# Bilinear contexts: one fp32 product or three products of rounded parts

### What is the reference?

```python
for l in range(L):                                   # L = 2, H = 384, 128 nodes, 64 graphs
    m_left  = einsum('bsh,oh->bso', h, W_left[l])
    m_right = einsum('bsh,oh->bso', h, W_right[l])
    u_left  = einsum('bih,bjh->bij', h, m_left) / temper
    u_right = einsum('bih,bjh->bij', h, m_right) / temper
    u = u_left*adj_tri + u_left*diag_mask + u_right*swapaxes(adj_tri, 1, 2)
    delta = exp(u) * adj
    attention = delta / (sum(delta, axis=2, keepdims=True) + 1e-10)
    h_lin = einsum('bsh,oh->bso', h, W_lin[l]) + b_lin[l]
    ctx = matmul(attention, h_lin)
    h = relu(layer_norm(ctx, ln_a[l], ln_b[l]))
```

### Which lines change?

ScalarE writes the transposed masked exponents rounded, and VectorE subtracts them from PSUM for a low part. VectorE's sum of value and bias stays in fp32; ScalarE copies it to a rounded high part, and GpSimd subtracts for the low part. The parts lie in the buffer of the mixed high parts, so that ScalarE's copies wait for the scores. Each context is three matmuls of these parts.

```diff
-            deltaT = sb("deltaT", [P, GROUP, NODES], stack=one_kind)
+            deltaT = [sb(f"deltaT_{part}", [P, GROUP, NODES], F32R, stack=one_kind) for part in ("high", "low")]
...
+        def value_part(part, g):
+
+            whole = mixed[:, 0, :, :, :, :].rearrange("p c g s n -> p (c g s n)")
+            return whole[:, (part * GROUP + g) * FEATS:(part * GROUP + g + 1) * FEATS]
...
-                    pe.wait_ge(value_ready, nth(b, 0))
+                    pe.wait_ge(value_summed, nth(b, 0))
...
-                pe.matmul(score_bank[g % 2][:, 0:FEATS], deltaT[:, g, :], value[:, g, :], start=True, stop=True)\
-                    .then_inc(context_in_psum, 1)
+                product(pe, score_bank[g % 2][:, 0:FEATS], [part[:, g, :] for part in deltaT], [value_part(part, g) for part in (0, 1)],
+                        start=True, stop=True).then_inc(context_in_psum, 1)
...
-                act.activation(deltaT[:, :, :], mix_bank[1][:, :].rearrange("p (g n) -> p g n", g=GROUP), ACT.Copy)\
-                   .then_inc(deltaT_ready, 1)
+                act.activation(deltaT[0][:, :, :], mix_bank[1][:, :].rearrange("p (g n) -> p g n", g=GROUP), ACT.Copy)\
+                   .then_inc(deltaT_high_ready, 1)
+
+            def take_value_high(t, g):
+                act.wait_ge(value_summed, nth(t - FIRST_B, g))
+                act.wait_ge(b_scores_done, (t - FIRST_B + 1) * PAIRS)
+                act.activation(value_part(0, g), value[:, g, :], ACT.Copy).then_inc(value_high_ready, 1)
...
                 if fresh(t + 1):
                     pre_norm(t + 1, (0, 1))
+                take_value_high(t, 0)
                 take_hT_high(t + 1, 0)
                 take_hT_high(t + 1, 1)
+                take_value_high(t, 1)
                 if fresh(t + 1):
                     pre_norm(t + 1, (2, 3))
+                take_value_high(t, 2)
                 take_deltaT(t)
+                take_value_high(t, 3)
                 take_hT_high(t + 1, 2)
                 take_hT_high(t + 1, 3)
...
-                   .then_inc(value_ready, 1)
+                   .then_inc(value_summed, 1)
+
+            def take_deltaT_low(t):
+                dve.wait_ge(deltaT_high_ready, t - FIRST_B + 1)
+                dve.tensor_tensor(deltaT[1][:, :, :], mix_bank[1][:, :].rearrange("p (g n) -> p g n", g=GROUP),
+                                  deltaT[0][:, :, :].bitcast(F32), ALU.subtract).then_inc(deltaT_ready, 1)
...
+                take_value(t, 3)
+                take_deltaT_low(t)
                 find_b_scales(t)
                 if t == FIRST_B + 1:
                     split_low(t // HALVES + 1, MATS - 1)
-                take_value(t, 3)
                 take_hT_low(t + 1, 2)
                 take_hT_low(t + 1, 3)
...
+            def split_value_low(t, g):
+                pool.wait_ge(value_high_ready, nth(t - FIRST_B, g))
+                pool.tensor_tensor(value_part(1, g), value[:, g, :], value_part(0, g).bitcast(F32), ALU.subtract)\
+                    .then_inc(value_ready, 1)
+
             def bilinear(t):
                 if fresh(t + 1):
-                    for pair in range(PAIRS):
-                        pre_rstd_of(t + 1, pair)
+                    pre_rstd_of(t + 1, 0)
+                split_value_low(t, 0)
+                if fresh(t + 1):
+                    pre_rstd_of(t + 1, 1)
+                for g in range(1, GROUP):
+                    split_value_low(t, g)
                 std_of(t, 0)
                 std_of(t, 1)
```

More of the change, by code:

```diff
@@ L232, in build @@
         mix_in_psum, mix_high_ready, mix_ready = sem("mix_in_psum"), sem("mix_high_ready"), sem("mix_ready")
-        value_in_psum, value_ready = sem("value_in_psum"), sem("value_ready")
+        value_in_psum, value_summed, value_high_ready, value_ready = (
+            sem("value_in_psum"), sem("value_summed"), sem("value_high_ready"), sem("value_ready"))
         b_scores_done, u_sides_done, u_done, b_exp_done = (
@@ L237, in build @@
             sem("b_delta_done"), sem("b_denom_done"), sem("b_r_done"), sem("b_r2_done"))
-        b_dT_in_psum, deltaT_ready, context_in_psum, context_ready = (
-            sem("b_dT_in_psum"), sem("deltaT_ready"), sem("context_in_psum"), sem("context_ready"))
+        b_dT_in_psum, deltaT_high_ready, deltaT_ready, context_in_psum, context_ready = (
+            sem("b_dT_in_psum"), sem("deltaT_high_ready"), sem("deltaT_ready"), sem("context_in_psum"), sem("context_ready"))
         b_stats_done, b_mv_done, b_var_done, std_done, std_eps_done, b_inv_done, b_rstd_done = (
```

### What does the profiler show before the change?

One profiled execution on the slowest core, in us unless ns is written; L12 is line 12 of the kernel. 1 busy time (PEld: TensorE's weight loads), 2 busy tenths in 40 slices (PEclk: granted clock), 3 DMA queues, 4 the chain that ended last, 5 costly groups with the idle time before them and its releaser, 6 DMA issues.

```text
span 371.3 us, 6521 instructions; the slowest of 8 cores (370.1 to 371.3 us)
## 1 busy us (share of the span) xinstructions
PE 364.2 (98%) x2240; PEld 324.5 (87%) x2240; DVE 296.2 (80%) x974; ACT 163.7 (44%) x365; POOL 120.0 (32%) x203
## 2 busy tenths in 40 slices
PE   6999999999999999999999999999999999999996
PEld 5898898898898898897898888888888888889996
DVE  4889899999978778899679699698699976446663
ACT  2433344252260342354456314344317369567780
POOL 3200860763660852951860000000010263012121
PEclk9999999999999999999999999999999999999997
DMA  7998901000103002200020004100000000000101
GB/s 176 312 264 278 217 17 50 16 0 14 52 2 100 29 1 65 64 0 2 2 65 0 1 7 142 45 2 0 2 0 1 2 0 3 2 22 23 45 28 59
DMA packets 9616, 19.55 MB, mean 53 GB/s; under 512 B 1648, under 2 KB 6640, under 8 KB 9456
## 3 DMA queue, kind: packets, MB, share of 16 engines
q1 hardware_dynamic: 9584, 19.14, 18.0%
HBM read 17.57 MB, written 1.57 MB: 52 GB/s over the span
## 4 chain that ended last, share of the span: by engine, by line
PE 95%; DMA 2%; DVE 1%; SPq 0%; ACT 0%; issue 0%; DVEq 0%
PE bank L119 22%; PE bank L121 21%; PE bank L120 21%; PE bank L651 6%; PE bank L364 4%; PE bank L428 4%; PE bank L429 4%; PE bank L550 3%; PE bank L634 3%; PE bank L402 2%; PE bank L620 2%; DMA raw_weights<-in_weights 2%; PE bank L419 1%; PE bank L412 1%; PE bank L541 0%; DVE mixed L1125 0%
## 5 line engine op out<-in xcount | busy, mean ns | idle before, releaser
L119 PE MATMUL bank<-weights_high,hT 128*128 128x384 f32 x288 | 101.1, 351 | 0.9 <-POOL weights_low L1466 0.8
L121 PE MATMUL bank<-weights_high,hT 128*128 128x384 f32 x288 | 96.7, 336 | 0.0
L120 PE MATMUL bank<-weights_low,hT 128*128 128x384 f32 x288 | 96.4, 335 | 0.0
L119 PEld LDWEIGHTS bank<-weights_high,hT 128*128 128x128 f32 x288 | 54.2, 188 | 2.6 <-DVE hT L935 0.9
L120 PEld LDWEIGHTS bank<-weights_low,hT 128*128 128x128 f32 x288 | 54.2, 188 | 0.9
L121 PEld LDWEIGHTS bank<-weights_high,hT 128*128 128x128 f32 x288 | 54.0, 188 | 0.0
L955 DVE TENSOR_TENSOR proj<-bank,directed_bias 128x384 f32<-128x384 f32 x72 | 39.0, 552 | 10.6 <-PE bank L121 10.4
L119 PE MATMUL bank<-hT,weights_high 128*128 128x512 f32 x108 | 44.2, 409 | 0.0
L121 PE MATMUL bank<-hT,weights_low 128*128 128x512 f32 x108 | 42.2, 391 | 0.0
L120 PE MATMUL bank<-hT,weights_high 128*128 128x512 f32 x108 | 42.1, 389 | 0.0
L730 ACT ACTIVATE h<-h,shift,rstd 128x384 f32<-128x384 f32 x24 | 17.0, 707 | 47.1 <-POOL shift L1376 47.0
(11 more groups left out here) (127 smaller groups left out, 745.5 us busy)
## 6 DMA issues: line engine op xcount, KB each, us to landing
raw_weights<-in_weights SPq DMA_DIRECT2D x17, 576.0 KB, 5.7
out<-features SPq DMA_DIRECT2D x8, 192.0 KB, 1.9
directed_bias<-in_directed_bias SPq DMA_DIRECT2D x1, 1152.0 KB, 17.7
features<-in_x SPq DMA_DIRECT2D x4, 192.0 KB, 3.9
features<-in_x SPq DMA_DIRECT2D x1, 768.0 KB, 12.0
raw_weights<-in_weights SPq DMA_DIRECT2D x3, 192.0 KB, 6.2
directed_bias<-in_directed_bias SPq DMA_DIRECT2D x3, 192.0 KB, 8.2
directed_gamma<-in_directed_gamma SPq DMA_DIRECT2D x1, 576.0 KB, 9.7
```

Of the source, the lines that this page charges most:

```text
L119: pe.matmul(out, left[0], right[0], start=start, stop=False)
L120: pe.matmul(out, left[0], right[1], start=False, stop=False)
L121: return pe.matmul(out, left[1], right[0], start=False, stop=stop)
```

### How long did it take before?

| | before |
|---|---|
| time, median of 3 | 374.35 us |
| profiled execution, its own time | 373.04 us |
| its span, slowest core | 371.3 us (370.1 to 371.3) |
| PE busy | 364.2 us (98%) |
| VectorE busy | 296.2 us (80%) |
| ScalarE busy | 163.7 us (44%) |
| GpSimd busy | 120.0 us (32%) |
| chain of waits, PE's share | 95% |
| context matmuls (L550), 32 records | 12.2 us busy |
| ScalarE copy 128x384 from PSUM (L710) | 486 ns |
| ScalarE norm of one graph (L705) | 702 ns |
| granted TensorE clock from 167 to 289 us | 1.00 |

### What did the forecast say?

TensorE was taken to bound the kernel, its chain of waits 95% PE. The terms summed as 374.35 + 2 x 2.7 + 2 x 0.25 = 380.2 us; predicted 380 us, range 376.5 to 383 us.

### Faster or slower?

The edit cost 2.3% of the run time.

| | before | after |
|---|---|---|
| time, median | 374.18 us (373.17 to 375.61, 4 runs) | 382.77 us (381.79 to 384.62, 4 runs) |
| ratio, with its 95% interval | | 1.0234 (1.0199 to 1.0269) |
| profiled execution, its own time | 373.04 us | 381.79 us |
| spans of the cores | 370.1 to 371.3 us | 377.4 to 380.0 us |

A forecast was written before the change was run, and what follows sets the result against it.

The forecast's parts named there:

- The direction: Whole kernel: slower by over 1%, chance 0.78; within 1% 0.18; faster by over 1% 0.04.
- the largest term: Two bilinear steps with a fresh normalisation: contexts start about 3.15 us late and end about 2.7 us late, 2 x 2.7.
- a saving that did not come: Contexts of each bilinear step: three rounded products replace each fp32 one, 4 x 0.13 = 0.5 us saved a step.
- the loss in the two other steps: Two bilinear steps without a fresh normalisation: contexts start 0.75 us later, saving near 0.5 us, about 0.25 us lost each.
- the clock: Gap ahead of the contexts: clock was granted in full before; the gap may cost a little more, no size given.
- The chain that was forecast: Fresh-normalisation steps: GpSimd's first low part delays the second power, then shift, values, ScalarE's norms and exponents' copy (about 203.9 us).

### Why was the prediction right in direction and short in size?

Forecast were 380 us, within 376.5 to 383; measured were 382.77 us, 8.6 us of loss where 5.9 were summed. The direction and the largest term came out by the mechanism that was forecast. Three smaller terms missed, all towards too little loss: a saving that did not come, the loss in the two other steps, and the clock. So the sum came out short, and the range held the time by 0.2 us only.

The main cause of the measured outcome is GpSimd's subtraction for the low parts of the values, above all the first one in the two bilinear steps whose next step has a fresh normalisation (the first and the last of the four). In GpSimd's fixed order it stands ahead of the second power. So that power, the shift that VectorE makes of it, the values behind the shift, ScalarE's norms and its copy of the exponents come late, and TensorE waits. With GpSimd's subtractions left out (the contexts are then of other numbers) the kernel took 377.25 us: of 8.6 us of loss 3.5 stayed, and the subtractions are the other 5.1. A second effect lies behind the order: with the two powers put first and nothing else changed, the kernel still took 382.17 us, because the subtraction then ran beside the shift and stretched it from 0.15 to 0.96 us. With the powers first and the first subtraction also held back until ScalarE had copied the second value, all four subtractions kept, it took 378.56 us: 4.8 us of loss stayed, and some 3.8 came back.

Step by step:

- *The contexts start 3.15 us late in the two steps with a fresh normalisation behind them, 0.75 us in the others.* Right: 2.95 and 2.85, and 0.73 twice. The chain that was forecast is the one in the trace. On a core whose step begins 0.18 us later than before, the second power ended at 200.53 us (200.25 forecast), the copy of value 1 at 201.74 (201.5), the copy of the exponents at 203.83 (203.9), their low part at 204.56 (204.65). The shift took 0.16 us there, so that the orders on the engines account for the late start with no operation stretched. What the account lacked is the contention between the two engines, which takes the order's place once the order is mended: with only the two powers put first, the start came forward by 0.65 and 0.2 us, of the 1.45 and 0.98 that holding the split back gave.
- *Three rounded products keep about 0.5 us a step, by the rotation of two banks with ScalarE's copies.* Wrong. From the first context to the next product it took 2.61 us before and 2.61 us after, at the full clock. The third context waits for ScalarE's copy of the first: it started 206.10 - 204.62 = 1.48 us after the first, where two triples at 0.52 us each would be 1.04. TensorE's saving turned into a wait. This is read from the timeline; no run changed the banks.
- *The two other steps lose 0.25 us each.* Wrong in size: 0.73 + (3.41 - 2.66) = 1.48 us in the first and 0.67 us in the second. In both the missing saving of 0.5 us is part of it. In the first a weight split of VectorE also stands between the denominators and the transposed parts that the mixing waits for, and the denominators took 0.88 us beside GpSimd (0.16 before). With GpSimd's subtractions left out they took 0.16 us, and that step lost 0.73 + 0.03 = 0.76 us.
- *The gap may cost a little more by the clock.* It did, by some 1 to 1.7 us, for which the sum had no term: on some cores the contexts after the pauses ran at a granted clock near half, 3.78 us instead of 2.61. With the pauses filled by products that nothing reads, all cores kept 1.00 in those stretches and the time was 381.07 us. The time is that of the slowest of eight cores, so that a fall on any of them counts.

The sum at the full clock: the four steps lose 2.95 + 1.48 + 0.67 + 2.84 = 7.9 us on a core that kept it, whose span grew by 6.9 us (378.2 against 371.3); about 1 us is made up between the steps. The other 1.7 us of the slowest core are put down to the clock. By parts, each loss taken against the kernel before that ran beside it: low part of the exponents with the three products 1.4 us, ScalarE's copies 2.1, GpSimd's subtractions 5.1, the clock's share among them. The runs come from different sessions on the chip, which agree within half a microsecond on the kernel before.

What stays open: in some runs one to three of the eight cores showed 0.91 of the clock in the first 20 us, ahead of anything that the change touches, and ran some 2 us behind from there; no run tells whether that has to do with it. What made the same pauses lower the clock on one core and not on another is not shown either.

### What carries over to other kernels?

Where work is moved to GpSimd, look at which small VectorE operations run beside it, and at who waits for those: here, once the powers came first, a subtraction of 1.0 us that nobody waited for yet turned a shift of 0.15 us into one of 0.96 us and, through three engines, into TensorE's wait. Work that is wanted late should stand behind what is urgent in its engine's order and be held back with a wait of its own: the better order alone gave nothing clear of noise (382.17 us), and one wait added to it gave back 3.6 us (378.56). And a product made cheaper gives nothing where two banks in turn and another engine's copy set the pace.

### What did the runs show of the hardware?

- Several small VectorE operations that read SBUF alone were held while a subtraction of GpSimd ran: the shift from 0.15 to 0.96 us, the masked exponent from 0.28 to 1.10, the denominators from 0.16 to about 0.9, the squared reciprocals from 0.16 to 0.85. Those with one operand in PSUM kept their time beside the same subtraction (value and bias 0.55 us, low part of the exponents 0.69 us), and so did the reciprocal with its single SBUF input (0.18 us). The Trainium skill, "SBUF — State Buffer", section "Who interferes with whom", says that a VectorE instruction with two SBUF inputs, or in a two-port mode such as `tensor_scalar` may enter, contends with a GpSimd instruction that reads SBUF, over a pair of ports that is locked and not shared out, and that the order of issue decides which of the two blocks. The trace agrees: the subtraction began first, at 199.35 us, and the shift, begun at 199.42, ended at 200.38 us, 0.02 us behind the subtraction's end.
- The granted clock fell in the contexts on some cores, to 0.55 on one (for the most part the lower level of 1.2 GHz) after 2.6 us of pauses in the 4.1 us ahead of them, in stretches that had kept 1.00 on all eight cores before the change. Another core of the same run kept 1.00, at 2.4 GHz, after as much; with products filling the pauses all eight kept it.
